# A second raw buffer for the expert weights, and another order of their four parts

**Profile.** One profiled execution on the slowest core, in us unless ns is written; L12 is line 12 of the kernel. 1 busy time (PEld: TensorE's weight loads), 2 busy tenths in 40 slices (PEclk: granted clock), 3 DMA queues, 4 the chain that ended last, 5 costly groups with the idle time before them and its releaser, 6 DMA issues. The chain is left out here.

```text
span 1014.7 us, 28191 instructions
## 1 busy us (share of the span) xinstructions
PE 929.0 (92%) x9079; PEld 776.3 (77%) x9080; DVE 653.0 (64%) x1810; ACT 530.0 (52%) x1058; POOL 242.9 (24%) x291
## 2 busy tenths in 40 slices
PE   2999799999998999999998779999999999999996
PEld 2787567777776777777776678889899899889875
DVE  4222677888888888888886545555555555555543
ACT  1232578888787878788876404233233333323331
POOL 4000000022222211122222331233223223224322
PEclk9899799999999999999997879999999999999999
DMA  4122111232223222322232242223223323322310
GB/s 89 54 66 74 32 53 52 74 86 79 90 85 94 82 75 70 92 81 79 82 90 75 73 130 74 48 39 58 47 43 59 48 43 58 49 43 46 45 28 2
DMA packets 70189, 65.56 MB, mean 65 GB/s; under 512 B 19772, under 2 KB 63734, under 8 KB 70006
## 3 DMA queue, kind: packets, MB, share of 16 engines
q1 hardware_dynamic: 51286, 47.30, 17.0%
q0 software_dynamic: 18272, 16.98, 9.7%
q10 hardware_dynamic: 576, 0.56, 0.2%
HBM read 37.87 MB, written 27.73 MB: 65 GB/s over the span
## 5 line engine op out<-in xcount | busy, mean ns | idle before, releaser
L1575 ACT ACTIVATE hg<-ps,b1s 128x256 f32<-128x256 f32 (+1 forms) x312 | 115.5, 452 | 261.6 <-PE ps L1734 261.6
L1734 PE MATMUL ps<-xs,ws 128*128 128x256 bf16 (+1 forms) x1872 | 199.4, 263 | 2.6 <-issue 1.9
L1734 PEld LDWEIGHTS ps<-xs,ws 128*128 x1872 | 171.5, 98 | 26.4 <-issue 4.7
L1749 PE MATMUL ps<-ws,hs 128*128 x1680 | 189.7, 273 | 0.0
L1749 PEld LDWEIGHTS ps<-ws,hs 128*128 128x128 bf16 x1680 | 163.8, 98 | 19.3 <-issue 0.3
L821 POOL TENSOR_TENSOR rstd<-var_e,minus_half 125x2 f32<-125x2 f32 x33 | 25.6, 776 | 439.9 <-DVE var_e L931 439.8
L1691 POOL DMA_INDIRECT out<-yt,target x70 | 113.9, 1628 | 48.1 <-issue 48.1
L671 ACT ACTIVATE p<-ps 125x752 f32<-125x752 f32 x128 | 102.1, 797 | 19.3 <-PE ps L1220 17.8
L1625 DVE CAST hs<-hg 128x1024 bf16<-128x1024 f32 (+1 forms) x78 | 49.9, 640 | 83.4 <-ACT hg L1575 83.1
L687 ACT ACTIVATE qs<-ps 2x500 fp32r<-2x500 f32 x128 | 74.0, 578 | 31.9 <-PE ps L1252 30.1
L1627 DVE TENSOR_TENSOR hs<-hg,hs 128x1024 bf16<-128x1024 f32 (+1 forms) x78 | 87.1, 1116 | 2.7
(11 more groups left out here) (220 smaller groups left out, 1582.7 us busy)
## 6 DMA issues: line engine op xcount, KB each, us to landing
wraw<-in_L_ffn_w SPq DMA_DIRECT2D x128, 128.0 KB
tile_in<-rows SPq DMA_DIRECT2D x31, 272.0 KB, 3.1
h_ln<-acc SPq DMA_DIRECT2D x17, 250.0 KB
acc<-ws SPq DMA_DIRECT2D x16, 250.0 KB
h_new<-acc SPq DMA_DIRECT2D x16, 250.0 KB
out<-h_new SPq DMA_DIRECT2D x16, 250.0 KB
out<-yt,target POOLq DMA_INDIRECT x70, 4.1
tile_in<-rows SPq DMA_DIRECT2D x8, 136.0 KB, 2.1
```

The source lines that it names most:

```text
L1575: ins = act.activation(hg[u][:, j, 0:n * 128], hidden(j)[:, 0:n * 128], ACT.Gelu, bias=b1s[:, bass.ds(e, 1), j])
L1734: mm = pe.matmul(hidden(j)[:, 0:m * 128], w, xs[u][:, c, xp, 0:m * 128], start=n == 0, stop=n == 3 * DC - 1)
L1749: mm = pe.matmul(ps[:, BY + u, t * D:(t + 1) * D], hs[u][:, j, hp, t * 128:(t + 1) * 128], w, start=j == 0 and hp == 0 and wp == 0, stop=j ...
```

**Starting point.**

| | before |
|---|---|
| median of 3 runs | 1015.02 us (1014.81 to 1018.6) |
| the profiled execution | 1016.59 us, span 1014.7 us |
| PE, DVE, ACT busy, whole span | 92%, 64%, 52% |
| PE, DVE, ACT busy, 60 to 490 us | 395.40, 335.85, 319.19 of 430.00 us |
| granted TensorE clock, 60 to 490 us | 0.98 |
| rounding of a part (ACT, L667), median of 64 | 610 ns |
| subtraction of a part (DVE, L870), median of 64 | 692 ns |
| second load of the last batch issued (SP L615) | at 546.59 us |
| issue to landing of a 136.0 KB load (tile_in) | 2.1 us |

**Computes.**

```python
h = _L0_tok_ref(x, ...)
h = h + _L0_attn_ref(_layernorm(h, axis=-1), ...)
h = h + _L0_ffn_ref(_layernorm(h, axis=-1), ...)
...
def _L0_ffn_ref(x, router_w, router_b, w1, b1, w2, b2):
    ...
    gates = jnp.sum(jax.nn.one_hot(topi, E, dtype=x.dtype) * topv[..., None], axis=-2)
    for e in range(E):
        h = jax.nn.gelu(jnp.einsum('bsd,df->bsf', x, w1[e]) + b1[e], approximate=False)
        y = jnp.einsum('bsf,fd->bsd', h, w2[e]) + b2[e]
        out = out + gates[..., e:e + 1] * y
```

**Change tried.** A second raw buffer is taken from the last part of the weights' own tile, which is written only in the last batch; the last batch uses the first buffer alone. The parts alternate between the buffers, each with a semaphore of its own. ScalarE rounds parts 0 and 1 at the end of the first step, part 2 at the end of the second, none in the third, part 3 at the end of the fourth. VectorE does likewise, but part 1 is subtracted in the second step, behind that step's first maxima. In the last batch the fourth part moves from behind the batch into its fourth step.

```diff
@@ -435,11 +435,16 @@
         masks_made, masks_copied = sem("masks_made"), sem("masks_copied")
         ln_loaded, res_loaded, scattered = sem("ln_loaded"), sem("res_loaded"), sem("scattered")
 
-        wraw = sb("wraw", [128, 2, D], F32)
-        w_loaded, w_high, w_low = sem("w_loaded"), sem("w_high"), sem("w_low")
+        last_part = ws[:, E - 1, DC - 1, :, :, :, :].rearrange("p w d s n -> p (w d s n)")
+        wraw = [sb("wraw", [128, 2, D], F32)[:, :, :],
+                last_part[:, 0:4 * D].bitcast(F32).rearrange("p (w d) -> p w d", w=2)]
+        w_loaded = [sem(f"w_loaded{u}") for u in range(2)]
+        w_high, w_low = sem("w_high"), sem("w_low")
         w1_rows = w1.rearrange("e (c p) f -> (e c) p f", p=128)
         w2_rows = w2.rearrange("e (j p) d -> (e j) p d", p=128)
         ws_parts = ws[:, :, :, :, :, :, :].rearrange("p e c w d s n -> p (e c) w d s n")
+
+        PARTS = ((0, 1), (2,), (), (3,))
 
         def w_part(b, d, s):
             return ws_parts[:, bass.ds(b, 1), :, d, s, :].rearrange("p o w n -> p (o w) n")
@@ -608,19 +613,21 @@
 
                 def load_part(b, d):
 
-                    if not (isinstance(b, int) and b == 0 and d == 0):
-                        sp.wait_ge(w_low, NG * b + d)
-                    sp.dma_start(wraw[:, 0, :], w1_rows[bass.ds(b, 1), :, d * D:(d + 1) * D]
-                                 .rearrange("o p f -> (o p) f")).then_inc(w_loaded, 16)
-                    sp.dma_start(wraw[:, 1, :], w2_rows[bass.ds(NG * b + d, 1), :, :]
-                                 .rearrange("o p f -> (o p) f")).then_inc(w_loaded, 16)
+                    own_buffer = isinstance(b, int) and b == LAST
+                    u = 0 if own_buffer else d % 2
+                    if not (isinstance(b, int) and b == 0 and d < 2):
+                        sp.wait_ge(w_low, NG * b + d - (not own_buffer))
+                    sp.dma_start(wraw[u][:, 0, :], w1_rows[bass.ds(b, 1), :, d * D:(d + 1) * D]
+                                 .rearrange("o p f -> (o p) f")).then_inc(w_loaded[u], 16)
+                    sp.dma_start(wraw[u][:, 1, :], w2_rows[bass.ds(NG * b + d, 1), :, :]
+                                 .rearrange("o p f -> (o p) f")).then_inc(w_loaded[u], 16)
 
                 def batch(b):
 
                     load_part(b, 0)
                     load_part(b, 1)
+                    load_part(b, 2)
                     residual(b - 1)
-                    load_part(b, 2)
                     load_part(b, 3)
                     keep(b - 1)
 
@@ -662,9 +669,10 @@
             @block.scalar
             def _(act):
                 def round_w(b, d):
-                    n = NG * b + d
-                    act.wait_ge(w_loaded, 32 * n + 32)
-                    act.copy(w_part(b, d, 0), wraw[:, :, :]).then_inc(w_high, 1)
+                    own_buffer = isinstance(b, int) and b == LAST
+                    u = 0 if own_buffer else d % 2
+                    act.wait_ge(w_loaded[u], 64 * b + 32 * (d if own_buffer else d // 2) + 32)
+                    act.copy(w_part(b, d, 0), wraw[u]).then_inc(w_high, 1)
 
                 def exps(n, g, q):
                     act.wait_ge(st_ps, 2 * n + q + 1)
@@ -792,8 +800,8 @@
                             exp_logits(b - 2)
                         if d == 3 and not last:
                             copy_turned(xt_ps, b + 2, xnt, xn_turned)
-                        if not (last and d == 3):
-                            round_w(b, d)
+                        for part in PARTS[d]:
+                            round_w(b, part)
 
                 for b in range(5):
                     body(b, b % 2, b, False)
@@ -802,7 +810,6 @@
                     body(2 * k + 6, 0, 5, False)
                 body(LAST, LAST % 2, LAST, True)
                 copy_o(NG * B - 1, NG - 1, LAST % 2)
-                round_w(LAST, NG - 1)
                 ln2(LAST - 1, (LAST - 1) % 2)
                 copy_turned(x2_ps, LAST - 1, late_x2t[0], x2_turned, BST)
                 copy_turned(turn_n_ps, LAST, ont, on_turned, BK)
@@ -867,7 +874,8 @@
 
                 def split_w(b, d):
                     dve.wait_ge(w_high, NG * b + d + 1)
-                    dve.tensor_tensor(w_part(b, d, 1), wraw[:, :, :], w_part(b, d, 0),
+                    u = 0 if isinstance(b, int) and b == LAST else d % 2
+                    dve.tensor_tensor(w_part(b, d, 1), wraw[u], w_part(b, d, 0),
                                       ALU.subtract).then_inc(w_low, 1)
 
                 def split_q(m, g):
@@ -1049,6 +1057,8 @@
                             logits(b - 2)
                         if more:
                             maxima(n + 2, 0)
+                        if d == 1:
+                            split_w(b, 1)
                         if d == 2 and back1:
                             norm_o(b - 1, 1)
                         if not (last and d > 0):
@@ -1082,8 +1092,9 @@
                             gates(b - 2, u)
                         if d == 3 and back2:
                             place(b - 2, u, before == 2)
-                        if not (last and d == 3):
-                            split_w(b, d)
+                        for part in PARTS[d]:
+                            if part != 1:
+                                split_w(b, part)
 
                 for b in range(5):
                     body(b, b % 2, b, False)
@@ -1094,7 +1105,6 @@
                 ln2_stats()
                 norm_o(LAST, 0)
                 norm_o(LAST, 1, BQ)
-                split_w(LAST, NG - 1)
                 logits(LAST - 1)
                 choose(LAST - 1)
                 add_res(LAST, False)
```

**Estimate beforehand.** In the attention part TensorE, VectorE and ScalarE were taken to release one another in turn, the last differing by step. About 3.5 us gained less 1.5 us in the last batch gave 2 us, about 1013 us, range 1007.5 to 1017.

**Outcome.** The edit cost 0.63% of the run time.

The kernel became slower: 1021.63 us median of 6 runs (1019.93 to 1026.35), against 1016.0 us for the kernel before, which was run again beside it (6 runs, 1014.81 to 1018.6). The ratio is 1.0063, with a 95% interval of 1.0034 to 1.0092.

What follows compares the result with a forecast made beforehand.

Steps and rivals of the forecast that it cites:

- 0.2 to 0.3 us a batch, 3 to 4 us in all: Middle batches, third step without its weight part: gain of 0.2 to 0.3 us a batch, 3 to 4 us in all.
- additions that cost "nothing": Second rounding ending the first step, subtraction early in the second: free, fitting ScalarE's 1.05 us and VectorE's 1.53 us waits.
- the fourth step would swallow part of what the third step gives: Fourth part's subtraction, already waiting 0.24 us for ScalarE: VectorE's other 0.4 us turns into a longer wait there.
- about 2 us once: Last batch, first step: ScalarE waits for the second load into the one raw buffer, costing about 2 us once.
- up to 0.7 us: Behind the last batch: the part that leaves the tail gives back up to 0.7 us.
- The way to the other side: Strongest counter-case: the last batch's wait spreads through its later steps and the fourth step gives nothing, 1018 us.

**Why the prediction was wrong.**

The prediction said 1013 us (1007.5 to 1017): 3 to 4 us gained in the middle batches, nothing lost by the work that was moved to earlier steps, and 1.5 us lost in the last batch. Measured were 1021.63 us, against 1016.0 us for the kernel before. Instead of 2 us gained, 5.6 us were lost by the medians.

**The main cause of the slower time is the last batch, and in it above all ScalarE's wait for a load.** The second raw buffer is missing there, since the buffer lies in memory that this batch itself fills; but ScalarE has both of the first two parts in its first step. It waits 3.55 us for the second load, and what stands behind it on ScalarE waits too. With the last batch alone in the new order the kernel takes 1021.41 us against 1017.27 us (ratio 1.0036, 1.0022 to 1.0050); with the last batch alone put back, the changed kernel falls from a ratio of 1.0063 to 1.0016 (0.9999 to 1.0033).

**The step that missed by most: "0.2 to 0.3 us a batch, 3 to 4 us in all", with additions that cost "nothing".** With only batches 2 to 14 in the new order, and at full clock throughout, these batches take 371.44 us against 370.59 us: 0.85 us lost where 3 to 4 us were to be gained.
- The prediction held that the fourth step would swallow part of what the third step gives, as its subtraction already waited for ScalarE. That was right, but it swallows nearly all. In the middle batches the maxima of the fourth step start 0.5 us earlier against the copy of v, the fourth part's subtraction then waits 0.59 us for ScalarE's rounding instead of 0.24 us, and in batches 7 to 14 only 0.49 us remain, 0.06 us a batch.
- The additions, a second rounding at the end of the first step and a subtraction in the second, were called free, the rounding because ScalarE waits 1.05 us ahead of the second step's layer norm. That wait is batch 7's and the longest of batches 2 to 14: in batches 2 to 5 it is 0.20 to 0.29 us, in batches 6 and 8 to 14 it is 0.44 to 0.47 us. In batch 2 the second rounding takes 0.51 us from start to start, and the layer norm moves by 0.21 us. Batches 2 to 6 lose 1.34 us together. The layer norm's push is not all of it, as the third step of batch 2 starts 0.51 us later; how the rest comes about was not run.
- Batches 0 and 1 stood in the sum with nothing. In six traces at the same granted clock (0.93) they take 55.63 and 55.64 us with the new order, 55.11 to 55.17 us with the old: 0.5 us lost.

**The step that failed by size: the last batch, "about 2 us once", less "up to 0.7 us" for the part that leaves the tail.** The start of the delay was forecast well. The load was to land 2.1 us behind its issue, and the rounding that waits for it started 2.3 us behind it. The layer norm was to start near 549.3 us on the time axis of the trace before, that is 7.24 us behind the last copy of v at 542.06 us; it was 7.35 us, 2.4 us later than before. TensorE stood 5.11 us where it had stood 2.74. Wrong was to expect something back for the part that leaves the tail. From the last copy of v to the experts' first load, at nearly the same granted clock (0.81 to 0.82), one trace each: 63.7 us with the last batch alone in the new order, 61.4 us with the new order but two raw buffers in that batch, 60.4 and 60.6 us with the old order. So the wait costs about 2.3 us, and the order itself 0.8 to 1.0 us more where up to 0.7 us were to come back. The rows show where that can come from: the fourth part's subtraction, with 0.68 us of waiting, now stands ahead of the next layer norm's statistics. Over all eight executions the stretch took 63.7 to 65.0 us with the wait and 58.8 to 62.2 us without, 3.6 us between the means, and part of that goes with the granted clock (0.77 to 0.81 against 0.79 to 0.87). The Trainium skill (TensorE: Matmul & The Clock Gate, "Architectural detail") states that the queues of ScalarE and VectorE are strictly first in, first out; the trace agrees, in that the layer norm, which started at 4.98 us before, starts at 7.35 us, only behind the rounding ahead of it.

**The way to the other side came in part.** The prediction named it: the last batch's wait spreads and the fourth step gives nothing, 1018 us. The fourth step did give nearly nothing, and the wait did pass on to TensorE. But this way too had the additions at nothing and the last batch too small.

**What stays open.** The medians differ by 5.6 us; the last batch alone gives 4.1 us (3.7 us by the ratio, 2.2 to 5.1 us by its interval), the order in batches 2 to 14 0.85 us in one pair of traces, and that in batches 0 and 1 0.5 us. How the last batch's loss divides into wait and order rests on one trace of each: with two raw buffers in that batch the time alone (ratio 1.0029, 1.0007 to 1.0052) does not tell. What the parts leave of the 5.6 us is small beside what half-clock stretches do to single runs. Five of them stood in the middle of the changed kernel's profiled execution, and its batches 2 to 14 took 376.50 us, 5.06 us more than the 371.44 us of an execution without them, about 1.0 us each. They do not need the new order in the middle: the kernel with the old order there and only the last batch changed had three of them in its profiled execution. With three small matmuls added to the changed kernel the profiled execution had none, and it still took 1020.93 us.

**What to carry to other kernels.**

A buffer that is borrowed from memory which gets filled at the end is missing exactly in the last round: look up what the new order does there before counting the gain of the others. One wait of 3.55 us at the end, on an engine that works in order, cost more than the rearrangement of thirteen batches moved either way (0.85 us lost).

A hole in a trace is read in several rounds, not in one: here it was 1.05 us in the batch that was looked at, 0.20 us in another, and under 0.5 us in eleven more. And where an engine is freed early, find the next instruction at which it has to wait for another engine: most of the 0.5 us that VectorE won was waited away there.

**What the runs showed of the hardware.**

In the profiled execution of the changed kernel TensorE went to half clock for 3.4 us right behind a stretch in which it was 91% busy (1.82 of 2.00 us). From about 359 us on this came at the same place of every second batch, while the same matmuls in the batch between, with 1.81 of 2.00 us busy ahead of them, ran at full clock. The stretches came back every 58 us (near 359, 417, 475 and 533 us); in the profiled execution of the changed kernel with three more matmuls a batch there were none between 170 and 540 us. The Trainium skill (TensorE: Matmul & The Clock Gate, "Part 1: The HAM clock gate") states that the clock gate has two levels only, and that the number of matmuls that one kernel runs at the lower level differs from run to run, by the gate's phase at the kernel's start. The traces agree as far as they go: the clock's records hold 0.5 and 1.0 and nothing in between, and six runs of the changed kernel have a mean granted clock between 0.957 and 0.972 and times between 1019.93 and 1026.35 us, the lowest clocks with the longest times. Whether it is the phase that brings a stretch here was not tried.
